# Loads split over two DMA queues: the head weights and attention vectors move from SyncE's queue to ScalarE's

## The chip, the cores and the metric

The kernel runs on the eight cores of one Trainium2 chip. Each core takes four of the 32 batches of x and its own copy of the adjacency matrix and of all weights; nothing is exchanged between the cores. The metric is the device time, in microseconds, of the slowest core.

## The reference

Two pre-norm residual blocks on x of 32 batches, 256 nodes and 256 features, in f32:

```python
h = jnp.maximum(_layernorm(x, axis=-1), 0.0)
x = x + deg[None, :, None] * (h @ Wi.T + b) + einsum('ij,bjo->bio', adj, h @ Wj.T)
h = jnp.maximum(_layernorm(x, axis=-1), 0.0)
x = x + gat_block(h)      # 4 heads of graph attention, ELU, one more head, ELU, FFN, layer norm
```

A head computes Wh = h W, the sums f1 = Wh a1 and f2 = Wh a2, the masked softmax of leaky(f1 + f2) over neighbours, and its product with Wh. Here "head weights" are W_heads (four matrices of 256 x 256, 256 KB each), "attention vectors" are a_heads (8 KB).

## The kernel before

Everything of a core lives in SBUF. A batch is a tile of 128 partitions by two rows of 256. Every f32 matrix product is done in three passes on a high and a low part of each operand, so each operand is split by ScalarE (high part) and VectorE or GpSimd (low part).

The order of work on each of the five engines is written out by hand as a flat list of calls at the end of each engine's block; an engine never goes past an entry that waits. Only semaphores tie the lists together. All loads are issued by SyncE (lines 212 to 231) in one fixed order: x of batch 0 (`load(0)`), the two halves of the first layer's weights (`wij`, 256 KB each), adj (256 KB), the attention vectors `a_h` (8 KB), the bias `b_l0` (one row of 1 KB copied to 128 partitions), `load(1)`, the four head weights into `wv`, `load(2)`, `load(3)`, then the output weights `wo` (1 MB), `a_o` and the small late ones.

The lists begin so:

- TensorE: 23 warm-up products on zeros; `turn_h1(0)` (transposes of the normalised batch 0); 4 more warm-up products; `turn_adjacency`, which needs adj; `first_products(0)`, twelve matmuls with the `wij` parts; `turn_w(0)`, which needs the first head weight; a wait on `ad_lo`; `turn_w(1)`, `turn_w(2)`; `neighbour_sums(0)`; `head_columns(0)` and `(1)`, which need `a_h`; `turn_h1(1)`; `turn_w(3)`; `head_columns(2)` and `(3)`; `first_products(1)`; the transposes of batches 2 and of the second norm of batch 0; `neighbour_sums(1)`; `first_products(2)`; and `features(0, 0)`, the first product of the attention block, with the matmuls `wv_hi,h2t_hi`.
- ScalarE: a wait on GpSimd's constants and one Exp that brings the activation table in (line 737); `wij_high(0)`, which needs the first half of `wij`; `affine_1(0, 1)`; `wij_high(1)`; `setup_degrees` (line 746), which needs adj; `h1t_high(0)`; `adjacency_high`.
- VectorE: `statistics_1(0)` (needs x of batch 0), `wij_low(0)`, `wij_low(1)`, `setup_mask` (needs the degrees), `setup_bias` (line 1096, needs `b_l0`), `h1t_low(0)`, `statistics_1(1)` (line 1135, needs x of batch 1), `adjacency_low` (gives `ad_lo`), `shift_1(1)` and so on; later `statistics_1(2)`, and `layer2_columns` (line 1128), which needs `wo` and `a_o`.

So the first twelve matmuls of a batch need adj, because the list puts `turn_adjacency` ahead of them; their second half also needs what VectorE does after `setup_bias`; and `turn_w(1)` needs x of batch 1, because `adjacency_low` stands behind `statistics_1(1)`.

Of the kernel before, what the change touches and what calls it, by code (L numbers as in the profile page):

```python
# [5 lines left out]
def gnn_block_kernel(nc, x, adj, adj_t, l0_wt, l0_b, w_heads, w_heads_t, a_heads, w_out, a_out, w1, b1, w2, b2, gamma, beta, out):  # L6
# [10 lines left out]
    P = 128  # L17
    BATCHES, N, D = x.shape
    H = w_heads.shape[0]
# [3 lines left out]
    NF = 2 * H  # L23
# [10 lines left out]
    with ExitStack() as ctx:  # L34
        def sb(name, shape, dt=F32):
            return ctx.enter_context(nc.sbuf_tensor(name, shape, dt))

        def sem(name):
            return ctx.enter_context(nc.semaphore(name))
# [9 lines left out]
        a_h, a_o = sb("a_h", [P, H, DT, 2]), sb("a_o", [P, 2, D])  # L49
# [42 lines left out]
        z, p, hh = ([a[:, h, :].rearrange("p (t n) -> p t n", t=NT) for h in range(H + 1)] for a in (z_all, p_all, hh_all))  # L92
# [14 lines left out]
        wv = z_all[:, :, :].rearrange("p h n -> p (h n)")[:, 0:DT * WVN].rearrange("p (k n) -> p k n", k=DT)  # L107
# [34 lines left out]
        heads_in = [sem(f"heads{h}_in") for h in range(H)]  # L142
        wij_in = [sem(f"wij{f}_in") for f in range(DT)]
        adj_in, b_l0_in, a_heads_in, wo_in, late_in = (sem(n + "_in") for n in ("adj", "b_l0", "a_heads", "wo", "late"))
# [51 lines left out]
        def unit(u):  # L196

            b, ts = UNITS[u]
            return b, ts, slice(ts[0], ts[-1] + 1), slice(ts[0] * P, (ts[-1] + 1) * P)
# [7 lines left out]
        @block.sync  # L207
        def _(sp):
            def load(b):
                sp.dma_start(x_all[:, b], x[b].rearrange("(t p) d -> p t d", p=P)).then_inc(x_loaded[b], 16)  # L210

            load(0)
            for f in range(DT):
                sp.dma_start(wij[:, f], l0_wt[:, f]).then_inc(wij_in[f], 16)
            sp.dma_start(adj_i, adj.rearrange("(t p) m -> p t m", p=P)).then_inc(adj_in, 16)
            sp.dma_start(a_h[:, :, :, :], a_heads).then_inc(a_heads_in, 16)
            sp.dma_start(b_l0[:, :], l0_b.partition_broadcast(P)).then_inc(b_l0_in, 16)
            load(1)
            for h in range(H):
                sp.dma_start(wv[:, :, NF + h * D:NF + (h + 1) * D],  # L220
                             w_heads[h].rearrange("(t p) o -> p t o", p=P)).then_inc(heads_in[h], 16)
            load(2)
            load(3)
            sp.dma_start(wo[:, :, 0:D], w_out.rearrange("(t p) o -> p t o", p=P)).then_inc(wo_in, 16)
            sp.dma_start(a_o[:, :, :].rearrange("p s d -> p (s d)"), a_out.partition_broadcast(P)).then_inc(wo_in, 16)
            sp.dma_start(w1_f[:, :, :], w1.rearrange("(t p) o -> p t o", p=P)).then_inc(late_in, 16)
            sp.dma_start(w2_f[:, :, :], w2.rearrange("(t p) o -> p t o", p=P)).then_inc(late_in, 16)
            with nc.allow_non_contiguous_dma("one column of biases"):
                sp.dma_start(b1_c[:, :], b1.rearrange("(t p) -> p t", p=P)).then_inc(late_in, 16)
            for row, vec in ((b2_r, b2), (gamma_r, gamma), (beta_r, beta)):  # L230
                sp.dma_start(row[:, :], vec.partition_broadcast(P)).then_inc(late_in, 16)
            for u in range(len(UNITS)):
                b, ts, t, n = unit(u)
                sp.wait_ge(out_ready, u + 1)
                sp.dma_start(out[b, n, :].rearrange("(t p) d -> p t d", p=P), x_all[:, b, t, :]).then_inc(out_stored, 16)
            sp.wait_ge(out_stored, 16 * len(UNITS))

        @block.gpsimd
        def _(pool):
# [58 lines left out]
            def pt_low(h, u):  # L298
                b, _, _, n = unit_of(h, u)
                pool.wait_ge(pv_psum[h], b)  # L300
                low(pt_s[h][1][:, :, n], p[h][:, :, n], pt_s[h][0][:, :, n], pt_hi[h], u + 1, pt_lo[h])
# [10 lines left out]
            def out_plus_b2(u):  # L312
                b, _, t, _ = unit(u)
                pool.wait_ge(late_in, LATE_IN)
                pool.wait_ge(y_ready, b)
                pool.wait_ge(hh_ready[LAST], u + 1)
                nc.gpsimd.tensor_tensor(ob2[:, t, :], hh[LAST][:, t, :], wide(b2_r)[:, t, :], ALU.add).then_inc(ob2_ready, 1)  # L317

            def hidden_low(u):
                b, _, _, n = unit(u)  # L320
                pool.wait_ge(f_lo, u)
                pool.wait_ge(f_full, u + 1)
                pool.wait_ge(y_psum, b)
                low(ff_s[1][:, :, n], ff[:, :, n], ff_s[0][:, :, n], f_hi, u + 1, f_lo)
# [407 lines left out]

        @block.scalar
        def _(act):

            act.wait_ge(constants, CONST_MEMSETS)
            nc.scalar.activation(table_loaded[:, :], neg_half[:, :], ACT.Exp)

# [896 lines left out]
```

## Time and profile before

| | |
|---|---|
| median of 3 runs | 158.02 us (157.81, 158.02, 158.78) |
| the profiled execution | 158.67 us |
| its slowest core (core 6), first to last instruction | 156.5 us |
| spans of the eight cores | 153.5 to 156.5 us |
| busy share on core 6 | TensorE 92%, VectorE 82%, ScalarE 71%, GpSimd 37% |
| DMA queue of all loads and stores | 6560 packets, 6.30 MB |

The time of an execution is that of its slowest core and stands 2.2 us above that core's span. A row of a trace below gives the start in microseconds from the span's first instruction, then a duration, the engine, the line of the kernel, the operation and its tiles; in brackets the idle time of the engine before it and what ended it.

### The profile page before, as it was taken

Reading aid. Unit: us, or ns where it says so; the run is one execution under the profiler, and the core shown is the slowest. Engines: PE = TensorE matmul, PEld = TensorE weight load, DVE = VectorE, ACT = ScalarE, POOL = GpSimd, SP = SyncE. Lnnn points to the kernel's source line nnn. Section 1 sums busy time; section 2 is a strip of 40 time slices with the busy share of each in tenths; the row PEclk is TensorE's granted clock in tenths of the full one; section 3 lists DMA queues with packets and bytes.
Section 4 is the critical chain, followed back from the end, with each engine's and each line's share of the span. In section 5 each row is a group of like instructions: output and inputs, shape, how many; then the busy total and the mean of one; then the engine's idle time right before and its main releaser. Section 6 shows DMA issues by size and latency. Waiting matters only on the chain. (4 is left out here: it accounts for less than half of the span.)

```text
span 156.5 us, 3305 instructions; the slowest of 8 cores (153.5 to 156.5 us)
## 1 busy us (share of the span) xinstructions
PE 144.3 (92%) x1028; PEld 131.8 (84%) x1029; DVE 128.0 (82%) x387; ACT 110.9 (71%) x266; POOL 58.6 (37%) x58
## 2 busy tenths in 40 slices
PE   6977989999599999999999999999999999988950
PEld 2455987889489999999899999999999999978830
DVE  1455989499998999889689787898944999969993
ACT  3263355673499999998889983999977995265420
POOL 1101340256705880855600300231435658330531
PEclk9999975899999999999999999999999999999997
DMA  5889979000000000000000000000000010010011
GB/s 125 162 216 332 302 124 77 12 0 0 6 0 0 0 2 4 0 0 0 6 0 0 2 4 0 0 0 0 8 0 0 6 67 0 4 67 0 0 67 67
DMA packets 6576, 6.50 MB, mean 42 GB/s; under 512 B 800, under 2 KB 6176, under 8 KB 6560
## 3 DMA queue, kind: packets, MB, share of 16 engines
q1 hardware_dynamic: 6560, 6.30, 17.0%
q8 instruction: 8, 0.13, 0.4%
q14 instruction: 8, 0.07, 0.1%
HBM read 5.25 MB, written 1.05 MB: 40 GB/s over the span
## 5 line engine op out<-in xcount | busy, mean ns | idle before, releaser
L310 POOL TENSOR_TENSOR p_all<-p_all,rinv 128x512 f32<-128x512 f32 x10 | 11.5, 1147 | 32.5 <-DVE rinv L1259 32.4
L823 ACT ACTIVATE z_all<-z_all,f 128x256 f32<-128x256 f32 x40 | 18.1, 511 | 3.3 <-DVE m L1233 3.3
L834 ACT ACTIVATE p_all<-z_all,negm 128x256 f32<-128x256 f32 x40 | 20.2, 517 | 0.3 <-DVE negm L1243 0.2
L1233 DVE CUSTOM_DVE_ANT_0 z_all<-bank,mask 128x256 f32<-128x256 f32 x40 | 14.5, 418 | 2.8 <-PE bank L478 1.6
L515 PE MATMUL bank<-wo_hi,ht_hi 128*128 128x258 f32 x64 | 13.6, 294 | 0.0
L390 PE MATMUL bank<-pt_hi,wh_hi 128*128 128x256 f32 x64 | 13.6, 293 | 0.0
L390 PE MATMUL bank<-wv_hi,h2t_hi 128*128 128x344 f32 x48 | 11.8, 326 | 1.7 <-DVE m L1233 1.7
L317 POOL TENSOR_TENSOR ob<-hh_all,b_r 128x512 f32<-128x512 f32 (+1 forms) x5 | 5.3, 1066 | 20.7 <-DVE hh_all L1294 12.8
L515 PE MATMUL bank<-wo_lo,ht_hi 128*128 128x258 f32 x64 | 12.9, 284 | 0.0
L390 PE MATMUL bank<-pt_hi,wh_lo 128*128 128x256 f32 x64 | 12.7, 279 | 0.0
L276 POOL TENSOR_TENSOR rs<-ve,neg_half 128x2 f32<-128x2 f32 x8 | 5.6, 697 | 18.9 <-DVE ve L1142 18.8
L400 PE MATMUL bank<-ident,p_all 128*128 128x128 f32 x80 | 12.0, 274 | 0.4 <-ACT p_all L834 0.4
L1284 DVE SCALAR_TENSOR_TENSOR hh_all<-p_all,bank 128x512 f32<-128x512 f32 x16 | 10.8, 681 | 1.3 <-ACT p_all L866 1.3
L866 ACT ACTIVATE p_all<-bank,minus_one 128x512 f32<-128x512 f32 x16 | 11.3, 704 | 0.4 <-PE bank L390 0.4
L390 PE MATMUL bank<-wv_lo,h2t_hi 128*128 128x344 f32 x48 | 11.4, 320 | 0.0
L1221 DVE SCALAR_TENSOR_TENSOR wh_lo<-bank,wh_hi 128x688 fp32r<-128x688 f32 x12 | 10.4, 866 | 1.2 <-ACT wh_hi L814 1.2
L814 ACT ACTIVATE wh_hi<-bank 128x688 fp32r<-128x688 f32 x12 | 9.0, 749 | 2.6 <-DVE f L1215 2.5
L515 PE MATMUL bank<-wo_hi,ht_lo 128*128 128x258 f32 x64 | 10.4, 284 | 0.3 <-DVE ht_lo L1307 0.3
L390 PE MATMUL bank<-pt_lo,wh_hi 128*128 128x256 f32 x64 | 10.3, 282 | 0.0
L515 PEld LDWEIGHTS bank<-wo_hi,ht_hi 128*128 128x128 f32 x64 | 9.9, 190 | 0.3 <-DVE wh_lo L1221 0.2
L400 PEld LDWEIGHTS bank<-ident,p_all 128*128 128x128 f32 x80 | 9.3, 141 | 0.8 <-DVE w2h_lo L1105 0.6
L251 POOL TENSOR_TENSOR pt_lo<-p_all,pt_hi 128x512 fp32r<-128x512 f32 x6 | 7.9, 1322 | 5.4 <-ACT p_all L856 5.4
(142 smaller groups left out, 439.7 us busy)
## 6 DMA issues: line engine op xcount, KB each, us to landing
x_all<-in_x_dram SPq DMA_DIRECT2D x4, 256.0 KB, 8.9
z_all<-in_L_gnn_W_heads_dram SPq DMA_DIRECT2D x4, 256.0 KB, 9.9
hh_all<-in_L_gnn_W_out_dram SPq DMA_DIRECT2D x1, 1024.0 KB, 8.9
out_dram<-x_all SPq DMA_DIRECT2D x3, 256.0 KB, 2.2
wij<-in_L_gnn_W_t_dram SPq DMA_DIRECT2D x2, 256.0 KB, 5.1
y_yg<-in_L_gnn_w_dram SPq DMA_DIRECT2D x2, 256.0 KB, 6.2
p_all<-in_adj_dram SPq DMA_DIRECT2D x1, 256.0 KB, 6.8
a_o<-in_L_gnn_a_out_dram SPq DMA_DIRECT2D x1, 256.0 KB, 11.5
```

The costliest lines, as they stand in the source:

```text
L251: nc.gpsimd.tensor_tensor(dst, full, hi.bitcast(F32), ALU.subtract).then_inc(lo_done, 1)
L310: nc.gpsimd.tensor_tensor(p[h], p[h], rinv[h][:, b].broadcast_to([P, NT, N]), ALU.mult).then_inc(pn_ready[h], 1)
L390: last = nc.tensor.matmul(dst, lhs, rhs, start=(fresh and step == 0 and m == 0), stop=(closing and step == 1 and m == len(passes) - 1))
L400: last = nc.tensor.transpose(dst[:, j, i * P:(i + 1) * P], src[:, i, j * P:(j + 1) * P], ident[:, :])
L515: last = nc.tensor.matmul(bank[:, BANK_L2[b] + i, 0:W2N], ht_s[q][:, k, i * P:(i + 1) * P], wo_s[r][:, k, :], start=(first and step == 0 a ...
L814: nc.scalar.activation(wh_s[0][:, :, c * CW:(c + 1) * CW], pair(BANK_WH[c][b])[:, :, 0:CW], ACT.Copy, bias=1.0).then_inc(wh_hi[c], 1)
L823: nc.scalar.activation(z[h][:, i, :], z[h][:, i, :], ACT.Prelu, bias=f1, alpha=SLOPE).then_inc(leaky_ready[h], 1)
L834: last = nc.scalar.activation(p[h][:, i, :], z[h][:, i, :], ACT.Exp, bias=m, accum_out=rsum[h][:, b, i, :])
L866: last = nc.scalar.activation(p[h], tiles(BANK_PV[h][u]), ACT.Exp, bias=minus_one[:, :])
L1221: nc.vector.scalar_tensor_tensor(out=wh_s[1][:, :, c * CW:(c + 1) * CW], in0=pair(BANK_WH[c][b])[:, :, 0:CW], scalar=1.0, in1=wh_s[0][:, : ...
L1233: last = nc.vector.tensor_tensor_reduce(z[h][:, i, :], tiles(BANK_ROWS[k][b])[:, h % 2, :], mask[:, i, :], 1.0, -3e38, ALU.add, ALU.max, m ...
L1284: nc.vector.scalar_tensor_tensor(out=hh[h], in0=p[h], scalar=1.0, in1=tiles(BANK_PV[h][b]), op0=ALU.min, op1=ALU.max).then_inc(hh_ready[h], 1)
```

## The change

Five loads are taken from SyncE's list and put at the head of ScalarE's, ahead of its first wait: the attention vectors and then the four head weights. In SyncE's list `load(1)` moves up to stand right behind adj, ahead of `b_l0`. No other call of any engine moves, and every semaphore and every wait stays.

```diff
             sp.dma_start(adj_i, adj.rearrange("(t p) m -> p t m", p=P)).then_inc(adj_in, 16)
-            sp.dma_start(a_h[:, :, :, :], a_heads).then_inc(a_heads_in, 16)
+            load(1)
             sp.dma_start(b_l0[:, :], l0_b.partition_broadcast(P)).then_inc(b_l0_in, 16)
-            load(1)
-            for h in range(H):
-                sp.dma_start(wv[:, :, NF + h * D:NF + (h + 1) * D],
-                             w_heads[h].rearrange("(t p) o -> p t o", p=P)).then_inc(heads_in[h], 16)
             load(2)
             load(3)
@@
         @block.scalar
         def _(act):
-
+            act.dma_start(a_h[:, :, :, :], a_heads).then_inc(a_heads_in, 16)
+            for h in range(H):
+                act.dma_start(wv[:, :, NF + h * D:NF + (h + 1) * D],
+                              w_heads[h].rearrange("(t p) o -> p t o", p=P)).then_inc(heads_in[h], 16)
             act.wait_ge(constants, CONST_MEMSETS)
             nc.scalar.activation(table_loaded[:, :], neg_half[:, :], ACT.Exp)
```

## Rows read from the trace of the kernel before

**Rows 1.** The cores' spans and mean granted clock.

```profile
core 0: 153.5 us, clock 0.980
core 3: 153.7 us, clock 0.978
core 6: 156.5 us, clock 0.973
```

**Rows 2.** Timeline, TensorE: first matmuls of first_products(0) and of features(0, 0), core 0.

```profile
10.23 0.70 PE L390 MATMUL bank<-wij_hi,h1t_hi 128*128 128x512 f32 x2
...
30.82 0.48 PE L390 MATMUL bank<-wv_hi,h2t_hi 128*128 128x344 f32 x2
```

**Rows 3.** The same two instructions on core 3.

```profile
10.71 0.71 PE L390 MATMUL bank<-wij_hi,h1t_hi 128*128 128x512 f32 x2
...
30.72 0.48 PE L390 MATMUL bank<-wv_hi,h2t_hi 128*128 128x344 f32 x2
```

**Rows 4.** The same on core 6, the slowest, with the last of first_products(0).

```profile
10.59 0.70 PE L390 MATMUL bank<-wij_hi,h1t_hi 128*128 128x512 f32 x2
...
12.53 1.09 PE L390 MATMUL bank<-wij_hi,h1t_lo 128*128 128x512 f32 x4
...
33.82 0.48 PE L390 MATMUL bank<-wv_hi,h2t_hi 128*128 128x344 f32 x2
```

**Rows 5.** Timeline of core 6: instructions that a load released.

```profile
5.31 0.63 ACT L764 ACTIVATE wij_hi<-wij 128x512 fp32r<-128x512 f32 x1 [3.07 <-DMA wij<-in_L_gnn_W_t_dram]
...
9.06 0.42 ACT L746 ACTIVATE ob<-p_all 128x256 f32<-128x256 int32 x1 [0.47 <-DMA p_all<-in_adj_dram]
...
13.27 0.75 DVE L1135 BATCH_NORM_STATS2 st<-x_all 128x6 f32<-128x256 f32 x2 [1.72 <-DMA x_all<-in_x_dram]
...
14.13 0.63 PE L421 MATMUL bank<-ident,z_all 128*128 128x128 f32 x4 [0.52 <-DMA z_all<-in_L_gnn_W_heads_dram]
```

**Rows 6.** Timeline of core 6, SyncE's queue: issues of adj, a_h, x of batch 1, head weights.

```profile
2.19 0.43 SPq L215 DMA_DIRECT2D p_all<-in_adj_dram  x1
...
2.67 0.47 SPq L216 DMA_DIRECT2D a_h<-in_a_heads_c_dram  x1
...
3.65 0.43 SPq L210 DMA_DIRECT2D x_all<-in_x_dram  x1
...
4.13 4.32 SPq L220 DMA_DIRECT2D z_all<-in_L_gnn_W_heads_dram  x4
```

**Rows 7.** Core 6 in windows: five engines' busy time; last columns: granted clock, DMA share, GB/s.

```profile
0.00:2.00 2.00, 0.81 (x2) 0.28 (x3) 0.27 (x1) 1.26 (x1) 0.77 (x8) 1.00 0.04 11
2.00:4.00 2.00, 2.00 (x6) 0.75 (x5) 0.52 (x2) 0.23 (x2) 0.00 (x0) 1.00 1.03 238
4.00:6.00 2.00, 2.00 (x9) 0.85 (x8) 0.98 (x6) 0.69 (x2) 0.71 (x1) 1.00 0.84 130
6.00:8.00 2.00, 2.00 (x12) 0.99 (x10) 0.84 (x2) 0.47 (x2) 0.00 (x0) 1.00 0.83 194
8.00:10.00 2.00, 1.29 (x8) 0.55 (x6) 0.69 (x2) 1.53 (x6) 0.00 (x0) 1.00 0.88 184
10.00:12.00 2.00, 1.89 (x10) 1.65 (x11) 1.55 (x4) 1.04 (x2) 0.00 (x0) 1.00 0.88 262
12.00:14.00 2.00, 1.61 (x7) 0.96 (x6) 0.73 (x2) 0.29 (x1) 0.00 (x0) 1.00 1.02 353
...
22.00:24.00 2.00, 2.00 (x9) 1.90 (x9) 1.75 (x8) 0.79 (x2) 0.87 (x2) 0.50 0.81 65
```

**Rows 8.** Timeline of core 1: its bias, released by the load of b_l0.

```profile
11.29 0.62 DVE L1096 TENSOR_SCALAR deg_b<-b_l,deg 128x256 f32<-128x256 f32 x2 [0.77 <-DMA b_l<-in_L_gnn_b_dram]
```

**Rows 9.** Timeline of core 6, TensorE: warm-up's end, first_products(1) at the lower clock, a wait.

```profile
8.27 1.03 PE L407 MATMUL bank<-zeros 128*128 128x512 bf16 x4
...
23.23 1.20 PE L390 MATMUL bank<-wij_hi,h1t_hi 128*128 128x512 f32 x2
...
27.64 1.02 PE L390 MATMUL bank<-wij_hi,h1t_lo 128*128 128x512 f32 x2
...
42.26 0.58 PE L390 MATMUL bank<-wv_hi,h2t_hi 128*128 128x344 f32 x2 [1.70 <-DVE m L1233]
```

## The prediction

> **What bounds the kernel now.** I read the spans of the cores first, then the timelines of three cores from their first load to the first product of the attention block, then DMA in windows of 2 us. The cores differ by 3 us though they do the same work [rows 1], so the question is where they part. `features(0, 0)` starts at 30.82 us on core 0, 30.72 on core 3 and 33.82 on core 6 [rows 2 to 4]. From there to the end of the span are 153.5 - 30.82 = 122.7, 153.7 - 30.72 = 123.0 and 156.5 - 33.82 = 122.7 us. The whole difference is thus made in the first 34 us, and what comes behind is a constant of 122.7. For this change the time is (start of `features(0, 0)` on the slowest core) + 122.7 + 2.2, where 2.2 is what the profiled execution's 158.67 us has beyond its span. That execution stands 0.65 us above the median of 158.02.
>
> The first 34 us have two parts. The first ends where `first_products(0)` starts, at 10.23, 10.71 and 10.59 us: about the same on all, and set by adj. ScalarE starts on adj at 9.06 us, having waited for its load [rows 5], and the first matmul follows 10.59 - 9.06 = 1.53 us later. The second part runs from there to `features(0, 0)`: 20.6 us on core 0, 20.0 on core 3, 23.2 on core 6. Core 6 waits for x of batch 1 on VectorE (1.72 us, until 13.27) and for the first head weight on TensorE (0.52 us, until 14.13) [rows 5]. I call 20.3 us the clean length, the mean of cores 0 and 3; the change can take core 6's 2.9 us beyond it away, but nothing of the 20.3.
>
> **The change part by part.**
>
> Issuing. SyncE loses five issues, 0.47 us for `a_h` and 4.32 for the head weights, which were stretched by a full queue [rows 6]. ScalarE gains them at its head. At SyncE's unhindered price of 0.43 to 0.47 us these are 2.3 us; ScalarE today is idle for 3.07 us ahead of `wij_high(0)` [rows 5], and this idle time hides them, at a cost of zero. At the stretched price (4.32 + 0.47 = 4.8 us) 1.7 us would stick out; those would delay only work on `wij` and batch 0 that is not due before adj, as long as adj comes later too. Zero to 1.7; I take zero, as the queue starts empty.
>
> The load of adj. This is the term that counts. Today x of batch 0 and `wij` (3 x 256 KB) stand ahead of it, so its last byte is byte 1,024 KB of the queue. Summing the windows, 22 KB had moved by 2 us, 498 by 4, 758 by 6, 1,146 by 8, 1,514 by 10, 2,038 by 12, 2,744 by 14 [rows 7]. Byte 1,024 falls at 6 + 266/194 = 7.4 us, and ScalarE has adj at 9.06: 1.7 us later. After the change 1,032 KB of ScalarE's are under way from about the same moment, as they are issued while SyncE issues x, `wij` and adj. If the DMA engines serve both alike, adj's last byte comes when some 2,000 KB have moved, at 11.9 us by today's rate, and adj is there at 13.6. If packets alternate one for one, `wij`'s rows of 2 KB outweigh the weights' of 1 KB; then 256 KB less go ahead of adj, byte 1,736 falls at 10.8, and adj is there at 12.5. From below: if the second queue takes nothing from the first, 9.06. The traffic share of 0.83 to 0.88 from 4 to 10 us [rows 7] leaves room for a little more rate, not for double. I take 13.0, between the two sharings: 3.9 us late.
>
> The Trainium skill says of SyncE's, ScalarE's and GpSimd's DMAs (DMA: Bandwidth & Descriptors, Issuing engines are not separate DMA queues) that they end up on the same 16 engines and interleave, and that a second issuing engine saves only the time of issuing. That speaks against this change; by it the second queue adds no rate and the sum stays as it is, while a rate as in the last windows before 14 us would put it 2 to 3 us lower. The shares below 1 don't decide between them.
>
> Behind adj. `first_products(0)` starts at 13.0 + 1.5 = 14.5. All 20.3 clean microseconds follow, as the weights have come by then and x of batch 1 nearly: in SyncE's queue it is 256 KB behind adj, 1 to 2 us. That is at 14 to 15, and VectorE wants it at about the same time. The gain is therefore core 6's 2.9 us.
>
> The order of `b_l0`. It now stands behind x of batch 1, and `setup_bias` stands ahead of `h1t_low(0)`, `statistics_1(1)` and `adjacency_low` on VectorE; the second half of `first_products(0)` and then `turn_w(1)` wait for these. Even today core 1 waits 0.77 us for `b_l0`, until 11.29 [rows 8], with x not ahead of it. With x ahead it comes at about 15 us, when VectorE has done the mask since 14.3: a wait of 0 to 1.2 us; I take 0.5, of which the second half of the products absorbs 0.2. So 0.3.
>
> Later loads. x of batches 2 and 3 and `wo` keep the same number of bytes ahead of them, while their users come later: zero, and nothing below it, since these gates are already counted away in the clean 20.3.
>
> Sum: 13.0 + 1.5 + 20.3 + 0.3 = 35.1 us for `features(0, 0)`, against 33.8 today. With 122.7 and 2.2 the time is 160.0 us; the granted clock, next, adds a little to that.
>
> **The rivals.**
>
> The clock falls in the gap. The warm-up products end at 8.27 + 1.03 = 9.3 us [rows 9]. Today the adjacency transposes follow within a microsecond; then they would follow at 14. TensorE stayed at its upper level (2.4 GHz, granted 1.00) in today's stretch with an idle time of 1.70 us [rows 9], so a gap of 4.7 lies beyond anything the trace shows to be harmless. At the lower level (1.2 GHz, granted 0.50 from 22 to 24 us [rows 7]) the twelve matmuls take 27.64 + 1.02 - 23.23 = 5.4 us [rows 9] against 12.53 + 1.09 - 10.59 = 3.0 [rows 4]: 2.4 us more, 162.4 in all. One core of eight is enough to set the time. The skill's page on TensorE (TensorE: Matmul & The Clock Gate, What's actually happening) calls the throttled state the default which activity releases; by it this rival would be the outcome on every core with a gap long enough. Chance 0.25.
>
> The delay is smaller. The engines move more with two queues, say 240 GB/s instead of 190 between 4 and 10 us; adj then comes at 11 to 11.5, `features(0, 0)` starts at 11.3 + 1.5 + 20.3 + 0.3 = 33.4, and the time is 158.3, no change: later at the front, without the waits behind. Chance 0.27.
>
> The other side: the two queues don't take from each other. Its place is the load of adj. If it comes by 9.4 us on every core, the waits for x of batch 1 and the first head weight are gone and nothing replaces them: 9.1 + 1.5 + 20.3 + 0.3 = 31.2, a time of 156.1, 1.2% faster. For it speaks that rates of 262 and 353 GB/s are seen from 10 to 14 us on one queue, against 130 to 194 before; the cause of the low rates isn't visible, and if it is a lag per packet, more packets under way would help. Against it: 1 MB extra has to go in the same microseconds. It decides at 9.4; from there to 11.0 the outcome is no change. Chance 0.13. That ScalarE's loads start late (behind its table) comes to the same, and is in it.
>
> **How the numbers follow.** The forecast, sharing without a fall of the clock, has 0.35, and its own range is 159.2 to 161.2 (adj at 12.5 to 13.6, `b_l0` 0 to 1.2). The clock's rival has 0.25, the smaller delay 0.27, the gain 0.13. The predicted time is 160.2: the 160.0 of the sum and 0.2 for the slowest of eight cores being a bit behind the one worked out. A measurement of this kernel tells 1% from no change, so faster is below 156.4 and slower above 159.6. Slower takes most of the forecast (0.29 of 0.35), the clock's 0.25 and a little of the smaller delay, 0.56; faster 0.14; the rest, 0.30, is within. The range of 8 in 10 leaves out half of the gain and the far end of the clock's rival: 156.8 to 163.0.
>
> **What would show it.** ScalarE's start on adj is the number to look at first: 13.0 by the forecast, 9.1 by the gain, 11.3 by the smaller delay. TensorE's idle time before the adjacency transposes tells the same. The granted clock from 13 to 18 us is 1.00 by the forecast and 0.50 by the clock's rival. The waits for x of batch 1 and the head weight are gone in all cases; the one for `b_l0` should be on VectorE in the forecast. `features(0, 0)` to the end should still be 122.7 us on all cores. The forecast fails if the DMA rate between 4 and 12 us comes out well above today's, or if something behind `features(0, 0)` shifts, which no row here suggests.

## The result, and the profile after

The changed kernel takes 163.13 us (median of 4 runs, 162.93 to 163.45) against 158.40 us for the kernel before (4 runs, 157.81 to 159.51): a ratio of 1.030, with a 95% interval of 1.025 to 1.035. It is slower by 4.7 us, where 1.8 to 2.2 were forecast, and lies just above the range of 156.8 to 163.0. Repeated beside other variants it came to 1.026 (1.022 to 1.031). A kernel's slow executions (one die longer at a lower granted clock, or the whole over 1.5% longer than its fastest) count in the medians but not in the ratios, so that the two can differ.

The cores' spans and granted clock. Columns: core, span, mean clock. The slowest is now core 7.

```profile
core 4: 158.0 us, clock 0.978
...
core 6: 155.9 us, clock 0.979
core 7: 161.3 us, clock 0.964
```

The timeline of core 7 from the issues to `features(0, 0)`: start, duration, engine, line, operation, and in brackets the idle time ahead of it with what ended it. These rows answer to [rows 4 to 6].

```profile
1.21 2.28 ACTq L733 DMA_DIRECT2D z_all<-in_L_gnn_W_heads_dram  x4
...
2.19 0.43 SPq L215 DMA_DIRECT2D p_all<-in_adj_dram  x1
...
6.26 0.63 ACT L763 ACTIVATE wij_hi<-wij 128x512 fp32r<-128x512 f32 x1 [1.25 <-DMA wij<-in_L_gnn_W_t_dram]
...
12.37 0.42 ACT L745 ACTIVATE ob<-p_all 128x256 f32<-128x256 int32 x1 [3.27 <-DMA p_all<-in_adj_dram]
...
13.42 1.09 PE L396 MATMUL bank<-ident,ob 128*128 128x128 f32 x4 [3.29 <-ACT ob L745]
14.16 1.20 PE L386 MATMUL bank<-wij_hi,h1t_hi 128*128 128x512 f32 x2
...
16.72 0.63 PE L386 MATMUL bank<-wij_lo,h1t_hi 128*128 128x512 f32 x2
17.08 0.62 DVE L1095 TENSOR_SCALAR deg_b<-b_l,deg 128x256 f32<-128x256 f32 x2 [3.34 <-DMA b_l<-in_L_gnn_b_dram]
...
18.22 0.74 DVE L1134 BATCH_NORM_STATS2 st<-x_all 128x6 f32<-128x256 f32 x2
18.35 1.19 PE L386 MATMUL bank<-wij_hi,h1t_lo 128*128 128x512 f32 x4 [1.00 <-DVE h1t_lo L1159]
...
19.38 1.80 PE L417 MATMUL bank<-ident,z_all 128*128 128x128 f32 x12
...
20.94 0.48 PE L386 MATMUL bank<-mj_hi,ad_hi 128*128 128x256 f32 x2
...
28.00 1.20 PE L386 MATMUL bank<-wij_hi,h1t_hi 128*128 128x512 f32 x2
...
38.60 0.48 PE L386 MATMUL bank<-wv_hi,h2t_hi 128*128 128x344 f32 x2
```

What is to be seen: ScalarE's issues take 2.28 us and hide. Adj comes at 12.37 instead of 9.06. VectorE then waits 3.34 us for `b_l0`, until 17.08. Neither x of batch 1 nor a head weight is waited for any longer; their waits have gone into the one for the bias. `features(0, 0)` starts at 38.60, and 161.3 - 38.60 = 122.7 us remain, the same constant as before.

Core 7 in windows of 2 us; the last three columns are the granted clock, the DMA share and GB/s.

```profile
12.00:14.00 2.00, 0.58 (x3) 0.61 (x4) 0.43 (x1) 1.39 (x5) 0.00 (x0) 0.78 0.77 177
14.00:16.00 2.00, 2.00 (x7) 1.63 (x6) 0.00 (x0) 0.60 (x1) 0.00 (x0) 0.50 0.57 121
...
28.00:30.00 2.00, 2.00 (x6) 1.61 (x7) 1.98 (x11) 1.60 (x3) 0.26 (x1) 0.50 0.05 12
```

Two things here were not in the sum. The DMA rate falls to 177 and 121 GB/s while the bias is awaited. And the clock is at its lower level (0.50) from 14 to 16 us and again from 28 to 30.

### The profile page after: what moved, and what is told of

The parts are those of the page before. It is cut to its first block and busy times, and to the rows that moved or that the text cites. A ratio compares the mean times of both kernels' runs of the same rounds, so it can differ in the third digit from the quotient of the medians.

```text
span 161.3 us, 3306 instructions; the slowest of 8 cores (155.9 to 161.3 us)
## 1 busy us (share of the span) xinstructions
PE 146.5 (91%) x1029; PEld 133.1 (83%) x1029; DVE 128.0 (79%) x387; ACT 110.7 (69%) x266; POOL 58.6 (36%) x58
## 5 line engine op out<-in xcount | busy, mean ns | idle before, releaser
L306 POOL TENSOR_TENSOR p_all<-p_all,rinv 128x512 f32<-128x512 f32 x10 | 11.5, 1147 | 32.5 <-DVE rinv L1258 32.4
L822 ACT ACTIVATE z_all<-z_all,f 128x256 f32<-128x256 f32 x40 | 18.1, 512 | 3.3 <-DVE m L1232 3.3
L386 PE MATMUL bank<-wv_hi,h2t_hi 128*128 128x344 f32 x48 | 11.7, 326 | 1.7 <-DVE m L1232 1.7
L511 PE MATMUL bank<-wo_lo,ht_hi 128*128 128x258 f32 x64 | 12.9, 283 | 0.0
L313 POOL TENSOR_TENSOR ob<-hh_all,b_r 128x512 f32<-128x512 f32 (+1 forms) x5 | 5.3, 1066 | 20.7 <-DVE hh_all L1293 12.9
L865 ACT ACTIVATE p_all<-bank,minus_one 128x512 f32<-128x512 f32 x16 | 11.3, 707 | 0.4 <-PE bank L386 0.4
L386 PE MATMUL bank<-wv_lo,h2t_hi 128*128 128x344 f32 x48 | 11.4, 319 | 0.0
L403 PE MATMUL bank<-zeros 128*128 128x512 bf16 x29 | 9.3, 483 | 1.2 <-DVE zeros L1081 1.2
L386 PE MATMUL bank<-pt_lo,wh_hi 128*128 128x256 f32 x64 | 10.3, 282 | 0.0
L511 PEld LDWEIGHTS bank<-wo_lo,ht_hi 128*128 128x128 f32 x64 | 9.9, 189 | 0.0
## 6 DMA issues: line engine op xcount, KB each, us to landing
x_all<-in_x_dram SPq DMA_DIRECT2D x4, 256.0 KB, 11.9
p_all<-in_adj_dram SPq DMA_DIRECT2D x1, 256.0 KB, 10.2
a_o<-in_L_gnn_a_out_dram SPq DMA_DIRECT2D x1, 256.0 KB, 13.3
```

What stands on the lines that cost most here:

```text
L306: nc.gpsimd.tensor_tensor(p[h], p[h], rinv[h][:, b].broadcast_to([P, NT, N]), ALU.mult).then_inc(pn_ready[h], 1)
L386: last = nc.tensor.matmul(dst, lhs, rhs, start=(fresh and step == 0 and m == 0), stop=(closing and step == 1 and m == len(passes) - 1))
L403: nc.tensor.matmul(bank[:, k, :], zeros[:, 0:P], zeros[:, :], start=True, stop=True)
L511: last = nc.tensor.matmul(bank[:, BANK_L2[b] + i, 0:W2N], ht_s[q][:, k, i * P:(i + 1) * P], wo_s[r][:, k, :], start=(first and step == 0 a ...
L822: nc.scalar.activation(z[h][:, i, :], z[h][:, i, :], ACT.Prelu, bias=f1, alpha=SLOPE).then_inc(leaky_ready[h], 1)
L865: last = nc.scalar.activation(p[h], tiles(BANK_PV[h][u]), ACT.Exp, bias=minus_one[:, :])
```

## The experiments

The table sets the profiled executions side by side: means over the eight cores of the moment at which ScalarE starts on adj, VectorE on the bias, TensorE on `neighbour_sums(0)`, and the length from there to `features(0, 0)`; then that product's start on the slowest core. All in us. The ratio is that of the timed runs to the kernel before. The profiled execution of e1 was its fastest (160.5, the others 162.5 to 163.4), so its row flatters it; that of e6 was its longest (163.6, the others 160.7 to 163.0), so its row is unkind to it.

| kernel | ratio (95%) | adj | bias | neighbour_sums(0) | to features(0, 0) | slowest |
|---|---|---|---|---|---|---|
| before | 1 | 8.6 | 10.3 | 14.9 | 17.0 | 33.8 |
| changed | 1.030 (1.025 to 1.035) | 11.5 | 15.9 | 20.0 | 16.7 | 38.6 |
| e5, changed again | 1.026 (1.022 to 1.031) | 11.4 | 15.8 | 20.6 | 16.2 | 37.7 |
| e1, bias ahead | 1.017 (1.006 to 1.028) | 11.3 | 12.9 | 17.9 | 16.4 | 35.8 |
| e2, order only | 1.001 (0.997 to 1.005) | 8.6 | 11.2 | 15.6 | 18.1 | 36.0 |
| e3, heads later | 1.075 (1.068 to 1.082) | 12.0 | 13.2 | 23.3 | 18.5 | 45.4 |
| e4, warm gap | 1.022 (1.016 to 1.028) | 11.6 | 15.8 | 20.0 | 16.6 | 38.3 |
| e6, bias first on ScalarE | 1.020 (1.012 to 1.027) | 12.9 | 14.1 | 19.4 | 16.3 | 38.7 |
| e7, one head | 1.000 (0.996 to 1.005) | 9.3 | 11.1 | 15.6 | 16.8 | 33.6 |
| e8, hold clock | 0.995 (0.991 to 0.999) | 8.6 | 10.3 | 14.9 | 15.5 | 31.4 |
| e9, bias rows, changed | 1.027 (1.021 to 1.032) | 11.9 | 14.2 | 18.8 | 16.7 | 36.9 |
| e10, hold clock, changed | 1.022 (1.016 to 1.028) | 11.7 | 16.2 | 20.5 | 15.4 | 37.7 |
| e11, bias rows, before | 0.996 (0.992 to 0.999) | 8.9 | 10.2 | 14.8 | 17.0 | 32.7 |
| e12, hold less | 1.000 (0.996 to 1.003) | 8.6 | 10.9 | 15.1 | 15.5 | 32.2 |
| e13, bias ahead, warm gap | 1.021 (1.016 to 1.026) | 11.6 | 13.3 | 18.4 | 16.7 | 36.6 |
| e14, all three | 1.012 (1.007 to 1.017) | 11.7 | 13.5 | 18.7 | 15.3 | 36.0 |

### Which part of the change costs: e5, e1, e2, e7

**e5** is the changed kernel once more.

> The changed kernel once more, beside the three variants below on the same chip, as the measure for them. Its ratio should repeat, 1.025 to 1.035. In the profile the slowest core's neighbour_sums(0) should start 3.7 to 4.0 us after the bias (or, where the clock fell late, up to 4.9).

Measured 1.026. The clock fell late on most of its cores and `neighbour_sums(0)` came 3.9 to 5.2 us behind the bias; the expectation of up to 4.9 was a little short.

**e1** takes the bias out from behind x of batch 1.

```diff
-            load(1)
             sp.dma_start(b_l0[:, :], l0_b.partition_broadcast(P)).then_inc(b_l0_in, 16)
+            load(1)
```

> The changed kernel with one line moved back: the load of b_l0 stands ahead of x of batch 1 again, the five ScalarE loads stay. Theory A (the late bias is what sets the changed kernel's time): b_l0 lands about with adj, at 13 instead of 17 us, VectorE's wait for it falls from 3.3 to under 1 us; what remains is the later adj with first_products(0) at the lower clock, so neighbour_sums(0) starts at about 19.4 instead of 20.9 on the slowest core and the time is 161.0 to 162.0. Theory B (the adj delay and the fall of the clock set the time, the bias wait is covered by them): no change, 163.1. Theory C (the bias is everything): 158.4.

Measured 162.87 us, ratio 1.017. The bias comes 3.0 us earlier on average and `neighbour_sums(0)` 2.0 us earlier, so in the traces it was a gate, a thing that ends last and sets the start of what follows, and C falls. The times don't decide between A and B: the four executions took 160.5, 162.5, 163.2 and 163.4 us, the ratio rests on the first two alone, and its interval overlaps that of the changed kernel. What takes the bias's place is visible on core 4, in the timeline:

```profile
12.58 0.62 DVE L1095 TENSOR_SCALAR deg_b<-b_l,deg 128x256 f32<-128x256 f32 x2
...
15.32 0.75 DVE L1134 BATCH_NORM_STATS2 st<-x_all 128x6 f32<-128x256 f32 x2 [1.53 <-DMA x_all<-in_x_dram]
```

The bias doesn't wait, and the wait for x of batch 1 is back, at 15.32. In the kernel before it ended at 13.27 on the slowest core [rows 5]. The load that the change meant to bring forward comes later than before, as adj does.

**e2** makes the other half of the change: SyncE's order alone, nothing on ScalarE's queue.

```diff
-            sp.dma_start(a_h...); sp.dma_start(b_l0...); load(1)
+            load(1); sp.dma_start(b_l0...); sp.dma_start(a_h...)
```

> The kernel before with SyncE's order changed alone: x of batch 1, then b_l0, then a_h, all on SyncE's queue, nothing on ScalarE's. Theory A (a bias behind x of batch 1 costs by itself): adj stays at 9.1 us, b_l0 lands at 12.5 to 13.5, neighbour_sums(0) starts 3.9 us after it, at 16.5 to 17.4; time 159 to 160, half a per cent to one per cent slower than before. Theory B (only sharing the engines with the head weights costs): 158.4, no change. If the order cost what the changed kernel lost, 162 to 163.

Measured 158.98, ratio 1.001: theory B. The bias comes at 11.2 instead of 10.3, with waits of 0.9 to 1.6 us, but `statistics_1(1)` has no wait of its own, so one is exchanged for the other. By itself the order costs nothing clear of the noise. By itself the sharing (e1) delays the bias by 2.6 us. Together they delay it by 5.6, more than the 0.9 + 2.6 of the two.

**e7** puts only `a_h` and the first head weight on ScalarE's queue, 264 KB instead of 1,032, the rest in the order of before.

```diff
-            for h in range(H):          # SyncE
+            for h in range(1, H):       # SyncE
+            act.dma_start(a_h...); act.dma_start(wv ... w_heads[0] ...)
```

> The kernel before with a_h and only the first head weight on ScalarE's queue (264 KB instead of 1,032 KB); b_l0, x of batch 1 and the other three head weights stay in SyncE's order. Theory A (adj is late by the bytes that go beside it, at about 190 GB/s): adj at 9.9 to 10.6, 1.2 us later than before and a third of the changed kernel's delay; the wait for the first head weight is gone; time 158.3 to 159.3, no change. Rival (a second queue costs a fixed amount whatever its bytes): adj at 12, time 160 to 161.

Measured 158.81, ratio 1.000. Adj comes at 9.25 on average, 0.64 us later, against 2.9 us for the whole megabyte. That is earlier than the 9.9 to 10.6 that theory A gave, but its mechanism fits: a quarter of the bytes costs about a quarter of the delay, and the rival of a fixed price for a second queue falls. The Trainium skill's statement that DMAs from several engines end up on the same 16 engines and interleave (DMA: Bandwidth & Descriptors, Issuing engines are not separate DMA queues) agrees with these two delays.

### When ScalarE issues: e3

The head weights are issued by ScalarE behind `affine_1(0, 1)`, with the bias ahead of x of batch 1.

```diff
             wij_high(0)
             affine_1(0, 1)
+            act.dma_start(a_h...)
+            for h in range(H): act.dma_start(wv ... w_heads[h] ...)
             wij_high(1)
```

> b_l0 ahead of x of batch 1 as before; a_h and the head weights on ScalarE's queue, but issued only after wij_high(0) and affine_1(0, 1), from about 6.5 us, when adj has mostly moved. Theory A (the cost of the second queue is bytes that go ahead of adj): adj at 9.1 to 9.8, the waits for x of batch 1 (1.7 us) and head 0 (0.5) shrink, time 156.5 to 157.8, faster than before. Rival (the second queue costs whenever its bytes move, or the issues on ScalarE delay wij_high(1) and the degrees): 158.4 to 160.

Measured 170.48 us, ratio 1.075, the worst of all. The theory falls; the rival named the right cause, the issues on ScalarE, at a fraction of its size. The timeline of core 4:

```profile
6.47 0.39 ACTq L915 DMA_DIRECT2D a_h<-in_a_heads_c_dram  x1
...
6.89 4.84 ACTq L917 DMA_DIRECT2D z_all<-in_L_gnn_W_heads_dram  x4
...
11.78 0.63 ACT L759 ACTIVATE wij_hi<-wij 128x512 fp32r<-128x512 f32 x1 [4.72 <-issue]
12.31 0.40 ACT L741 ACTIVATE ob<-p_all 128x256 f32<-128x256 int32 x1
...
20.12 0.63 PE L417 MATMUL bank<-ident,z_all 128*128 128x128 f32 x4 [0.73 <-DMA z_all<-in_L_gnn_W_heads_dram]
```

Four issues take 4.84 us, and ScalarE does nothing else meanwhile: its row for adj shows no DMA wait (nor does it on any other core), and starts at 12.31 because the engine was busy issuing. The head weights are issued only when SyncE has issued x of all batches and the 1 MB of `wo`, and land late: TensorE waits for them three times on this core, 0.73 us until 20.12, 3.11 until 23.86 and 1.56 until 26.50.

### What made the bias so late: e6, e9, e11

**e6** loads `b_l0` first on ScalarE's queue.

```diff
-            sp.dma_start(b_l0...)
+            act.dma_start(b_l0...)      # ahead of a_h
```

> The changed kernel with b_l0 loaded first on ScalarE's queue instead of behind x of batch 1: the bias lands by 6 us and waits for nothing but the degrees; x of batch 1 follows adj directly. Theory A (two gates in the changed kernel, the bias above, adj and x of batch 1 below): no bias wait, adj at 11.5 to 12.5 as in the changed kernel, x of batch 1 at 14 to 15; neighbour_sums(0) of the slowest core at 17.8 to 18.8, time 160.2 to 161.5, ratio 1.011 to 1.019. Theory B (the bias gate is all): 158.5. Theory C (it is nothing): 163.

Measured 161.49 us, ratio 1.020 (1.012 to 1.027), just above theory A's ratio; B falls, while C's 163 (1.026 to 1.030 for the changed kernel) is not quite excluded. No core waited for the bias. But this is no clean repair: adj came at 12.9 us on average, later than theory A's 11.5 to 12.5, and `neighbour_sums(0)` of the slowest core at 21.4, not at 17.8 to 18.8. The trace shows what the small load did at the head of a queue (core 4; window, granted clock, DMA share, GB/s last):

```profile
2.00:4.00 2.00, 2.00 (x6) 0.76 (x5) 0.00 (x0) 0.00 (x0) 0.00 (x0) 1.00 0.19 27
...
1.68 4.67 ACTq L733 DMA_DIRECT2D z_all<-in_L_gnn_W_heads_dram  x4
...
8.13 0.75 DVE L1134 BATCH_NORM_STATS2 st<-x_all 128x6 f32<-128x256 f32 x2 [7.00 <-DMA x_all<-in_x_dram]
```

Averaged over the cores, 79 and 123 GB/s moved from 2 to 6 us, against 231 and 196 in the changed kernel. x of batch 0 was there at 7.8 to 9.1 us instead of 3.7 to 4.4, and ScalarE's four issues took 4.0 to 5.4 us instead of 2.1 to 3.0. The low rate went where the load of the bias went.

**e9** lets the load read 128 different rows of 1 KB instead of one row 128 times, in the changed kernel. The sums then use other numbers than the bias.

```diff
-            sp.dma_start(b_l0[:, :], l0_b.partition_broadcast(P))
+            sp.dma_start(b_l0[:, :], w1[0:P, :])
```

> The changed kernel in which the load of b_l0 reads 128 different rows of 1 KB (the first half of w1) instead of one row of 1 KB 128 times; same place in the queue, same bytes, same packets, but the numbers that are added are not the bias. Theory A (128 reads of one row are slow by themselves, which is why the DMA rate falls to some 130 to 180 GB/s around 12 to 16 us and the bias comes 4.3 us behind adj): the bias lands 1.5 to 2.5 us behind adj, the wait for it shrinks to under 1.5 us, time 160.5 to 161.5. Rival (it is late by its place in the queue and by the sharing alone): bias 4 us behind adj, time 162.2 to 163.2.

The bias follows adj by 2.3 us instead of 4.3. Core 2 of e9, windows with the rate in the last column, and its bias:

```profile
12.00:14.00 2.00, 0.52 (x5) 0.49 (x5) 0.43 (x1) 1.39 (x5) 0.00 (x0) 1.00 0.95 272
14.00:16.00 2.00, 2.00 (x7) 1.56 (x6) 0.80 (x3) 0.60 (x1) 0.00 (x0) 0.56 0.99 337
...
15.20 0.62 DVE L1095 TENSOR_SCALAR deg_b<-b_l,deg 128x256 f32<-128x256 f32 x2 [1.40 <-DMA b_l<-in_L_gnn_w_dram]
```

272 and 337 GB/s stand where core 7 of the changed kernel has 177 and 121. Averaged over the cores it is 268 and 300 against 160 and 187. The edit changes the tensor that is read as well as the number of its rows; but in e6 the bias itself, in another place, took the low rate with it. So the load of 128 KB from one row holds the engines up: theory A on the mechanism. On the time it fails: 162.33 us, ratio 1.027, no better than the changed kernel. The bias was no longer the last gate on most cores. On cores 1 and 5, which keep the upper clock until 24 us, `neighbour_sums(0)` still follows it by 3.9 us; on the other six the clock falls before 16 us, as on core 2, and it comes 4.1 to 5.8 us behind.

**e11** makes the same edit in the kernel before.

> The kernel before in which the load of b_l0 reads 128 different rows of 1 KB instead of one row 128 times (the numbers added are not the bias). If one row read 128 times is slow by itself, what stands behind it comes earlier: x of batch 1 and the first head weight by 1 to 2 us, their waits (up to 1.7 us) go, time 156.8 to 157.8. Rival (the load is no slower than another): 158.4 to 158.8, no change.

Measured 157.31 us, ratio 0.996 (0.992 to 0.999), as forecast. The waits for x of batch 1 and the head weight are gone on all cores, and core 6 moves 340 GB/s in the window in which the kernel before moves 184 [rows 7]:

```profile
8.00:10.00 2.00, 1.01 (x6) 0.28 (x3) 0.69 (x1) 0.59 (x2) 0.00 (x0) 1.00 1.04 340
```

So the low rate around 8 to 10 us of the kernel before was one small load. That of 4 to 6 us (172 GB/s on average before, 163 here) is not, and its cause stays open; from 6 to 8 us it is 178 before and 213 here.

### The clock: e4, e10, e8, e12

**e4** fills the gap before adj in the changed kernel.

```diff
-            warm_up(4, 2)
+            warm_up(20, 2)
```

> The changed kernel with 20 instead of 4 warm-up products ahead of the adjacency transposes (16 more of some 0.22 us each, 3.5 us), which fill the gap in which TensorE waits for adj; the granted clock should then be 1.00 from 12 to 17 us. Theory A (first_products(0) at the lower clock is hidden, since its second half waits for the bias anyway): 162.5 to 163.5, no change. Rival (the fall of the clock is the 2.4 us that the forecast gave it): 160.5 to 161.

Measured 162.36 us, ratio 1.022 (1.016 to 1.028). The clock is 1.00 on all cores until 18 us; between 18 and 34 us it still falls on each of them. The timeline of core 7 shows why so little is won:

```profile
14.42 0.71 PE L386 MATMUL bank<-wij_hi,h1t_hi 128*128 128x512 f32 x2
...
16.84 0.61 DVE L1095 TENSOR_SCALAR deg_b<-b_l,deg 128x256 f32<-128x256 f32 x2 [2.71 <-DMA b_l<-in_L_gnn_b_dram]
...
18.11 1.20 PE L386 MATMUL bank<-wij_hi,h1t_lo 128*128 128x512 f32 x4 [1.58 <-DVE h1t_lo L1159]
...
20.70 0.49 PE L386 MATMUL bank<-mj_hi,ad_hi 128*128 128x256 f32 x2
```

The faster products wait 1.58 us instead of 1.00, and `neighbour_sums(0)` starts 20.70 - 16.84 = 3.86 us behind the bias, as in the changed kernel (20.94 - 17.08 = 3.86). Theory A's mechanism holds on this core; its range was met but for 0.1 us.

**e8** and **e10** put seven warm-up products around `head_columns`, whose matmuls are two columns wide, in the kernel before and in the changed one.

```diff
             head_columns(0)
+            warm_up(2, 7)
             head_columns(1)
+            warm_up(2, 7)
...
             head_columns(2)
+            warm_up(3, 7)
```

> The kernel before with seven more warm-up products on zeros (two after head_columns(0), two after head_columns(1), three after head_columns(2)); no load is touched. Two cores of the changed kernel kept the upper clock in first_products(1) and went from neighbour_sums(0) to features(0, 0) in 14.6 us instead of 16 to 17.8. Theory (the fall of the clock there costs 1.5 to 3 us, and products of full width in that stretch hold it): granted clock 1.00 from 20 to 28 us, seven products cost at most 1.5 us of which 0.5 lies in an idle time, time 156.0 to 157.5. Rival (the clock falls anyway, or the stretch is bound by VectorE): 158.5 to 159.5.

> The changed kernel with the seven further warm-up products around head_columns. Theory (part of the loss is that first_products(1) runs wholly at the lower clock on the slowest core, 1.4 us beyond what the clean cores of before pay): granted clock 1.00 from 24 to 32 us, the stretch from neighbour_sums(0) to features(0, 0) 15.3 us on all cores instead of 14.6 to 17.7, time 160.8 to 161.8. Rival (the stretch is bound by VectorE whatever the clock): 162.5 to 163.5.

e8 takes 157.66 us (0.995), e10 162.22 (1.022). The granted clock is 1.00 on all cores, in e8 up to 44 us and in e10 from 24 to 44 us, and `neighbour_sums(0)` to `features(0, 0)` falls to 15.5 and 15.4 us on average. On seven cores of e8 it is 15.3 or 15.4 us; on core 0 it is 17.1, at the same clock. Core 6 of e8, where the kernel before has 0.50 [rows 7]:

```profile
22.00:24.00 2.00, 2.00 (x10) 1.61 (x10) 2.00 (x10) 1.91 (x3) 0.06 (x1) 1.00 0.91 172
```

e8 is faster than the kernel before by 0.5%, with an interval of 0.1 to 0.9%. e10's time is above what its theory gave (160.8 to 161.8), on the rival's doorstep, though the stretch did shrink.

**e12** tries four products instead of seven (one, one and two).

> The kernel before with four further warm-up products (one after head_columns(0), one after head_columns(1), two after head_columns(2)) instead of the seven that brought it to 0.995. If four are enough to hold the clock, the stretch from neighbour_sums(0) to features(0, 0) falls from 15.3 to 14.7 us, time 156.8 to 157.4. Rival (four don't hold it on every core): the clock falls to 0.50 near 22 us on some core, 158 to 158.8.

Ratio 1.000. The clock held on seven cores and fell to 0.72 and 0.50 on core 0, as the rival had it. On five cores the stretch was 14.7 to 14.9 us, about as expected. On two others, cores 3 and 7, it was 16.5, and `features(0, 0)` came 6.1 instead of 4.4 us behind `neighbour_sums(1)`. The rows of cores 2 and 3 show where they part; VectorE and GpSimd each split one half of `wv`:

```profile
26.66 1.22 DVE L1108 TENSOR_TENSOR wv_lo<-z_all,wv_hi 128x1032 fp32r<-128x1032 f32 x1
26.72 3.46 POOL L251 TENSOR_TENSOR wv_lo<-z_all,wv_hi 128x1032 fp32r<-128x1032 f32 x1 [3.99 <-ACT wv_hi L771]
...
26.73 2.43 POOL L251 TENSOR_TENSOR wv_lo<-z_all,wv_hi 128x1032 fp32r<-128x1032 f32 x1 [3.98 <-ACT wv_hi L771]
26.77 3.49 DVE L1108 TENSOR_TENSOR wv_lo<-z_all,wv_hi 128x1032 fp32r<-128x1032 f32 x1
...
30.91 1.19 PE L390 MATMUL bank<-wij_hi,h1t_lo 128*128 128x512 f32 x4 [1.41 <-DVE h1t_lo L1163]
```

The first two rows are those of core 2, the other three those of core 3. Where VectorE starts 0.06 us ahead of GpSimd, its split takes 1.22 us; where it starts 0.04 us behind, 3.49 us, and TensorE then waits 1.41 us for VectorE's next result. Core 7 of e12 (3.47 us) and core 0 of e8 (2.83 us) show the same; on every other core of all profiles, where GpSimd's half was not under way, it took 1.22 or 1.23 us. This was seen only with the added products; why GpSimd gets in first there isn't shown.

### Repairs together: e13, e14

**e13** joins e1 and e4; **e14** adds the seven products of e10.

> The changed kernel with two of its repairs at once: b_l0 ahead of x of batch 1 again, and the 16 warm-up products more that hold the clock while TensorE waits for adj. Alone they brought 1.030 and 1.026 (two measurements of the changed kernel) to 1.017 and 1.022. Theory A (the two gates lie side by side between adj and neighbour_sums(0), so one repair only uncovers the other): with both, first_products(0) runs at the upper clock with its second half not kept waiting, first_products(0) to neighbour_sums(0) is 4.1 to 4.8 us on all cores, slowest neighbour_sums(0) at 17.5, ratio 1.008 to 1.014. Rival (the gates are independent and small, the rest is the adj delay): 1.017, no better than the bias alone.

Measured 1.021 (1.016 to 1.026): theory A falls, and so does the rival's 1.017. Beside e4, which holds the clock alone (1.022), the bias moved ahead has brought nothing that the times show, though `neighbour_sums(0)` comes 1.6 us earlier on average. On core 5 the timeline has two reasons:

```profile
9.62 4.48 PE L403 MATMUL bank<-zeros 128*128 128x512 bf16 x20
...
11.27 0.42 ACT L745 ACTIVATE ob<-p_all 128x256 f32<-128x256 int32 x1 [1.12 <-DMA p_all<-in_adj_dram]
...
13.94 0.60 PE L396 MATMUL bank<-ident,ob 128*128 128x128 f32 x4
...
16.27 0.75 DVE L1134 BATCH_NORM_STATS2 st<-x_all 128x6 f32<-128x256 f32 x2 [2.50 <-DMA x_all<-in_x_dram]
```

Adj was there at 11.27, and the warm-up products still ran to 13.9; VectorE waited for x of batch 1 until 16.27. Not two gates lie side by side, but three: the bias, the low clock and x of batch 1.

> As the run before, with the seven further warm-up products around head_columns besides: bias ahead, clock held in the gap and in first_products(1). What then is left is adj's delay of 2.9 us alone. Theory A (adj's delay passes through to the end in full, less the 1 to 2 us of waits for x of batch 1 and the first head weight): ratio 1.000 to 1.008, against 0.995 for the same seven products in the kernel before. Rival (the delay is taken up by idle time behind, or something unnamed remains): below 0.998, or 1.012 and above.

Measured 1.012 (1.007 to 1.017), above theory A's 1.008. Against e8, with the same clock, it is 1.7%, or 2.7 us, with intervals that allow 0.8 to 2.7%; adj comes 11.7 - 8.6 = 3.1 us later there. That is what adj's delay would give if it passed through nearly in full. It isn't shown to be that alone: on core 1, the slowest, VectorE still waited 2.01 us for the bias, until 16.82; the 16 warm-up products put 0.5 us between adj and `first_products(0)`; and six cores waited 0.5 to 2.0 us for x of batch 1, so nothing is won back from the old waits.

## Why the prediction was wrong

The direction and the mechanism of the first term, the bytes beside adj, were right; the size was not. On the slowest core the terms were:

| term | forecast | measured, core 7 |
|---|---|---|
| adj | 13.0 | 12.4 |
| adj to first_products(0) | 1.5 | 1.8 |
| first_products(0) to neighbour_sums(0) | 4.4 | 6.8 |
| neighbour_sums(0) to features(0, 0) | 16.2 | 17.7 |
| start of features(0, 0) | 35.1 | 38.6 |

The clean length of 20.3 is split here at `neighbour_sums(0)` into 4.1 and 16.2, and the 0.3 for the bias is with the 4.1.

- **The load of adj** was priced by its mechanism and came out 0.6 us too late on the slowest core and 1.5 too late on average. e7's proportion speaks for the bytes beside it. With two queues 196, 242 and 305 GB/s moved from 4 to 10 us, against 172, 178 and 187 before: the smaller-delay rival was right about the rate, and its 11 to 11.5 us for adj is the average. From 8 to 10 us that isn't owed to the second queue, as e11 moves 298 GB/s on one. For 4 to 8 us no run settles it.
- **The order of `b_l0`** is the step that failed. "A wait of 0 to 1.2 us; I take 0.5 ... So 0.3": it was a wait of 3.34 us on the slowest core, and the stretch that holds it took 6.8 us where 4.4 were forecast. That it is the bias, with the clock second, shows in the averages of this stretch over the cores: 4.5 us before, 6.8 changed (7.7 in e5), 6.1 with the clock held (e4), 5.0 with the bias ahead (e1), 4.4 with both (e13; it begins 0.9 us later there, behind the warm-up products). Two things were missing. The load was counted as 128 KB, while it holds up the engines (with other rows 2.1 of the 4.3 us between adj and bias are gone, e9). And its delay behind x of batch 1 was taken from one queue: order alone costs the bias 0.9 us (e2), sharing alone 2.6 (e1), both together 5.6. In time the repairs of the bias give back between nothing and 1.3% (e1, e6, e9, and e13 against e4); other gates end soon after it.
- **The clean length** is the second term that was too small, by 1.5 us. It assumed what cores 0 and 3 had. In those the clock rose again early. On core 7 all of `first_products(1)` ran at 0.50, which is the 1.5 us more; e8 and e10 show that this stretch is 15.4 to 15.5 us when the clock holds.
- **"The gain is core 6's 2.9 us"** did not come. e1 has x of batch 1 at 14.9 on average against 11.9 before: with 8 KB less ahead of it in its own queue, it is 3.0 us later. And the 2.9 us were never all owed to the loads: only 1.3 of them lie ahead of `neighbour_sums(0)` (5.4 us on core 6 against 4.1), the other 1.6 behind it, where core 6 waits for no load and the clock is low. Cores 4, 5 and 7 of the kernel before took 17.3 to 18.3 us there too.
- **The rival of the clock** happened as a fact and not as a price. TensorE was idle ahead of the adjacency transposes for 1.6 to 3.5 us, not for 4.7, as the warm-up products ended later than forecast (13.42 - 3.29 = 10.1 us on core 7). The clock fell by 14 us on cores 0, 1, 5, 6 and 7, not on 2 and 3, and on 4 only after 16 us; but most of the 2.4 us vanishes behind the bias, as e4 shows. Its 162.4 was near the result by luck. The Trainium skill (TensorE: Matmul & The Clock Gate, What's actually happening) calls the throttled state the default, which activity releases. The trace agrees in part: the three cores that were idle for 3.29 us or more all fell, of the five with 1.6 to 2.7 us two did by 14 us.
- **The other side** (queues that don't take from each other) is out: adj was 10.0 us at the earliest.
- The cost of issuing was rightly zero, but only because it came at the very start: 4.84 us in e3, and 4.0 to 5.4 in e6 behind the load of the bias. The constant of 122.7 us held on all cores (122.5 to 122.8).

What stays open: the low DMA rate from 4 to 8 us, and how the 4.7 us divide between adj, the bias and the clock. e9's profile has `features(0, 0)` 1.7 us earlier on its slowest core than the changed kernel's, but its profiled execution (161.7 us) was 0.6 us below its own median.

## What to carry to other kernels

Here a second issuing engine did not make the loads as a whole come earlier; it decided whose bytes went in front. Before moving a load off a queue, sum the bytes that will then go beside the load that everything waits for. Price a small load by what it reads, not by its bytes alone, and look at what stands behind it: a 128 KB load from one row was late behind the large ones (the changed kernel), and at the very front it made all of them late (e6). On an engine that computes, issue loads only at the very start or where it has time to be held up. When several gates end within a microsecond or two of each other, taking one away proves little; the length between two fixed points of the timeline on every core tells more than the time.

## What was not expected of the hardware

- One row of 1 KB read 128 times into 128 partitions cut the rate of the core's whole DMA stream: 160 and 187 GB/s against 268 and 300 with 128 different rows (12 to 16 us, means of eight cores), 187 against 298 in the kernel before (8 to 10 us), and 79 and 123 against 231 and 196 with the row read first (e6, 2 to 6 us).
- The stretch of issues isn't a matter of how much the issuer's own queue holds. SyncE's four issues took 4.32 us [rows 6], which the prediction put down to a full queue. ScalarE's four took 2.28 at the start (core 7) and 4.84 in e3 (core 4), on a queue that had carried nothing but 8 KB, and 4.0 to 5.4 in e6, begun at 1.7 us behind the load of one row.
- Seven products on zeros of 512 columns, 2 to 3 at a time between matmuls of 2 columns, held the granted clock at 1.00 on all eight cores (e8, e14); four did so on seven (e12).
- Two splits of the same shape on VectorE and GpSimd: VectorE's takes 1.22 us when it starts first and 2.8 to 3.5 us when GpSimd's is under way (e8, e12).
